# Shorter leads of x and v, and group norm at the head of the last turn of the z stream

## The diff under test

LEAD_X goes from 10 to 6, V_ODD from 7 to 3, V_EVEN from 6 to 2; the points at which the layer norm's parts stand in the steps move with them. GpSimd shifts and scales a group ahead of the normalisation of the group before it. In the last third of the stream the chunk of x is loaded and measured after two tiles instead of four (in its first turn still after four), in the very last turn before all tiles; the group norm follows there, with two tiles' statistics put into its waits, and its scratch lies in another region. The means of the second group of x are taken among the last weight residuals.

```diff
--- before.py
+++ after.py
@@ -44,9 +44,9 @@
 R = 8
 PERIOD = 2 * R
 FIRST = 16
-LEAD_X = 10
-V_ODD = 7
-V_EVEN = 6
+LEAD_X = 6
+V_ODD = 3
+V_EVEN = 2
 AFTER = 2
 
 
@@ -72,6 +72,7 @@
     GRP = 32
     assert NX == T * QT_LOOPS
     BEFORE_X = 4
+    LATE_X = 2
 
     x_rows = x.rearrange("o s (p t) c -> p (o s) (t c)", t=T)
     out_rows = out.rearrange("o s (p t) c -> p (o s) (t c)", t=T)
@@ -132,9 +133,9 @@
                  for reg in (reg_x, reg_z) for i in range(3)]
         lraw = sb("lraw", [P, 512], F32)
         mk = sb("mk", [P, N], F32)
-        tmp = reg_z[:, 0:GRP * NX * 2].rearrange("p (g x) -> p g x", g=GRP)
-
-        gn = reg_z[:, 1024:1024 + 6 * GRP].rearrange("p (a g) -> p a g", a=6)
+        tmp = reg_a[:, 2304:2304 + GRP * NX * 2].rearrange("p (g x) -> p g x", g=GRP)
+
+        gn = reg_a[:, 3072:3072 + 6 * GRP].rearrange("p (a g) -> p a g", a=6)
 
 
         ident = sb("ident", [P, P], F32)
@@ -321,10 +322,10 @@
                 sp.dma_start(xch.rearrange("p n g e -> p (n g e)"), x_flat[:, bass.ds(f, XB * C)])\
                   .then_inc(xc_load, 16)
 
-            def feed(i):
+            def feed(i, before_x):
 
                 for b in range(ITER):
-                    if b == BEFORE_X:
+                    if b == before_x:
                         f, taken = at(i + 1, XB * C), at(i + 1, 1)
                         sp.wait_ge(xst_done, taken)
                         load_chunk(f)
@@ -340,8 +341,10 @@
                 if n == BEFORE_X:
                     load_chunk(0)
                 load_z(n * ZB, n)
-            with sp.Fori(0, T * QT_LOOPS - 1) as i:
-                feed(i)
+            with sp.Fori(0, (T - 1) * QT_LOOPS + 1) as i:
+                feed(i, BEFORE_X)
+            with sp.Fori((T - 1) * QT_LOOPS + 1, T * QT_LOOPS - 1) as i:
+                feed(i, LATE_X)
 
 
             def load_x(row, slot):
@@ -452,7 +455,7 @@
                             divide_std(pool, t - 1, half).then_inc(lg_scaled, 1)
                         pool.wait_ge(lg_scaled, 2 * t)
                     for b in range(ITER):
-                        if last and b == BEFORE_X:
+                        if last and b == 3:
                             pool.wait_ge(zt_pe, 4 * (NB - 3))
                             pool.wait_ge(zst_done, NB - 3)
                             for e in range(2):
@@ -502,21 +505,32 @@
             scale_x(0, 0)
             centre(0, 0)
             shift(0, 1)
+            scale_x(0, 1)
             normalise(0, 0)
-            scale_x(0, 1)
             centre(0, 1)
             normalise(0, 1)
+            residual(0, 0)
+            shift(1, 0)
+            scale_x(1, 0)
             loop_start[0] = 1
-            with pool.Fori(1, NG // 2) as it:
+            with pool.Fori(1, NG // 2 - 1) as it:
                 for e in range(2):
-                    shift(it, e)
-                    scale_x(it, e)
                     centre(it, e)
-                    residual(it - 1, e)
+                    residual(it - 1 + e, 1 - e)
+                    shift(it + e, 1 - e)
+                    scale_x(it + e, 1 - e)
                     normalise(it, e)
             loop_start[0] = 0
-            residual(NG // 2 - 1, 0)
-            residual(NG // 2 - 1, 1)
+            last = NG // 2 - 1
+            centre(last, 0)
+            residual(last - 1, 1)
+            shift(last, 1)
+            scale_x(last, 1)
+            normalise(last, 0)
+            centre(last, 1)
+            residual(last, 0)
+            normalise(last, 1)
+            residual(last, 1)
 
 
         @block.scalar
@@ -581,7 +595,7 @@
                             if b == 6:
                                 weights_hi(t - 1, 0)
                                 weights_hi(t - 1, 1)
-                        if last and b == 6:
+                        if last and b == 3:
                             act.wait_ge(gn_var, 1)
                             act.activation(gn[:, 5, :], gn[:, 4, :], ACT.Sqrt).then_inc(gn_std, 1)
 
@@ -625,11 +639,11 @@
                     act.activation(vh[:, q // 4 % 2, u:u + 2, :].rearrange("p u n -> p (u n)"), ps_vx[i % 2][:, :],
                                    ACT.Copy).then_inc(vh_sb, 1)
 
-                m = ln_group(it, c, {1: -5, 2: 1}, 17)
+                m = ln_group(it, c, {1: -2, 2: 6}, 11)
                 if m:
                     wait(act, ln_centred, it, 2, m + 1)
                     square(m)
-                m = ln_group(it, c, {1: -3, 2: 5}, 13)
+                m = ln_group(it, c, {1: 1, 2: 9}, 7)
                 if m:
                     wait(act, ln_normed, it, 2, m + 1)
                     wait(act, x_pe, it, R, 4 * (m - 1))
@@ -708,12 +722,10 @@
             dve.scalar_tensor_tensor(wo_lo[:, :, :], wo[:, :, :], wscale[:, 2:3], wo_hi[:, :, :],
                                      ALU.mult, ALU.subtract).then_inc(w_ready, 1)
 
-            def group_norm():
+            def group_norm(stats):
 
                 cnt = 2 * NX
                 dve.wait_ge(xst_done, NX)
-                dve.wait_ge(zt_pe, 4 * (NB - 2))
-                dve.wait_ge(zst_done, NB - 2)
                 link(dve.tensor_reduce(gn[:, 0, :], xst3[:, :, :, 1], axis=AX_X, op=ALU.add))
                 link(dve.tensor_scalar(gn[:, 0, :], gn[:, 0, :], 1.0 / cnt, None, ALU.mult))
                 dve.tensor_copy(gn[:, 1, :], gn[:, 0, :]).then_inc(gn_part, 1)
@@ -723,6 +735,7 @@
                 link(dve.tensor_reduce(gn[:, 2, :], tmp, axis=AX_X, op=ALU.add))
                 link(dve.tensor_reduce(gn[:, 3, :], xst3[:, :, :, 2], axis=AX_X, op=ALU.add))
                 link(dve.scalar_tensor_tensor(gn[:, 2, :], gn[:, 2, :], float(XB), gn[:, 3, :], ALU.mult, ALU.add))
+                stats(0)
                 dve.wait_ge(gn_mm, 1)
                 for e in range(2):
                     dve.tensor_copy(gn_mean[:, :].rearrange("p (g e) -> p g e", e=2)[:, :, e], ps_w[1][:, 0:GRP])
@@ -730,6 +743,7 @@
                 link(dve.tensor_tensor(gn[:, 3, :], gn[:, 3, :], gn[:, 3, :], op=ALU.mult))
                 dve.scalar_tensor_tensor(gn[:, 2, :], gn[:, 2, :], 1.0 / (cnt * XB), gn[:, 3, :],
                                          ALU.mult, ALU.add).then_inc(gn_part, 1)
+                stats(1)
                 dve.wait_ge(gn_mm, 2)
                 dve.tensor_scalar(gn[:, 4, :], ps_w[1][:, GRP:2 * GRP], EPS, None, ALU.add).then_inc(gn_var, 1)
                 dve.wait_ge(gn_std, 1)
@@ -800,7 +814,8 @@
                         ins.then_inc(zst_done, 1)
 
                     weave = first and t
-                    for b in range(BEFORE_X):
+                    before_x = 0 if last else LATE_X if t == T - 1 and not first else BEFORE_X
+                    for b in range(before_x):
                         if weave and b == 0:
                             mask_term(t - 1)
                         z_stats(b)
@@ -819,8 +834,8 @@
                             weights_lo((t - 1) * 2 * T + LO_AT.index(g))
                     ins.then_inc(xst_done, 1)
                     if last:
-                        group_norm()
-                    for b in range(BEFORE_X, ITER):
+                        group_norm(z_stats)
+                    for b in range(2 if last else before_x, ITER):
                         if last and b == ITER - 1:
                             mask_term(T - 1)
                         z_stats(b)
@@ -866,8 +881,15 @@
             biased(T - 1, 1)
             normalised(T - 1, 0)
             normalised(T - 1, 1)
-            for w in range(2 * T * (T - 1), 2 * T * T):
+            for n, w in enumerate(range(2 * T * (T - 1), 2 * T * T)):
                 weights_lo(w)
+                if n == 1:
+                    dve.wait_ge(ln_scaled, 2)
+                    mean_of(1, 0)
+                if n == 3:
+                    mean_of(1, 1)
+                    dve.wait_ge(ln_summed, 4)
+                    mean_out()
 
 
             def step(it, c):
@@ -889,20 +911,20 @@
                     wait(dve, g_sb, it, 2 * PERIOD, 2 * c + 2)
                     dve.scalar_tensor_tensor(ps_o[c % 2], ps_o[c % 2], 1.0 / W_SCALE, gate[:, c % 2, :, :],
                                              ALU.mult, ALU.mult).then_inc(gated_sb, 1)
-                m = ln_group(it, c, {1: -8, 2: -2}, 20)
+                m = ln_group(it, c, {1: None, 2: 3}, 14)
                 if m:
                     wait(dve, ln_scaled, it, 2, m + 1)
                     mean_of(m, 0)
-                m = ln_group(it, c, {1: -7, 2: -1}, 19)
+                m = ln_group(it, c, {1: None, 2: 4}, 13)
                 if m:
                     mean_of(m, 1)
                     wait(dve, ln_summed, it, 4, 2 * m + 2)
                     mean_out()
-                m = ln_group(it, c, {1: -5, 2: 1}, 17)
+                m = ln_group(it, c, {1: -2, 2: 6}, 11)
                 if m:
                     wait(dve, ln_squared, it, 2, m + 1)
                     variance_of(0)
```

(11 more changed lines are left out.)

## What the kernel has to compute

```python
xn  = group_norm(x, groups=32)                  # mean and variance over the whole of S, N and 2 channels
zn  = layer_norm(z, gamma_z, beta_z)
w   = softmax(zn @ w_z + b_z + INF * (mask - 1), axis=keys)       # 8 heads, 384 x 384
mn  = layer_norm(xn, gamma_m, beta_m)           # over 64 channels
v   = mn @ w_v + b_v                            # 8 heads x 32
o   = einsum('bhqk,bskhc->bsqhc', w, v)         # the pair-weighted average
g   = sigmoid(mn @ w_g + b_g)
out = x + (o * g) @ w_o + b_o
```

## The kernel as it stood

| what | us |
|---|---|
| median of 3 runs | 3037.58 |
| profiled execution, its time and its span | 3037.72, 3035.9 |
| TensorE busy | 2879.1 (95%) |
| VectorE, ScalarE, GpSimd busy | 2203.5, 1947.0, 1731.7 |
| ScalarE's idle time before the sigmoids (L617), most of it for TensorE | 695.8 (690.9) |
| TensorE busy in 370 to 400 us, in 400 to 460, in 460 to 500 | 1.54, 35.31, 30.43 |
| statistics of one chunk of x, of one z tile (VectorE) | 10.55, 2.74 |
| a group of x from issue to landing | 4.8 |
| one group of 8 steps in the middle (power to power on GpSimd, 1510.17 to 1550.51) | 40.3 |

### Profiler output for the unedited kernel

How to read it: one execution, slowest core, us unless ns; L and a number is a source line. 1 busy time by engine, 2 the same in 40 slices (tenths; PEclk the granted TensorE clock), 3 DMA queues, 4 the chain that set the end, 5 groups by cost and what they waited for, 6 DMA issues and landing times.

```text
span 3035.9 us, 158242 instructions
## 1 busy us (share of the span) xinstructions
PE 2879.1 (95%) x70202; PEld 2069.6 (68%) x70202; DVE 2203.5 (73%) x3533; ACT 1947.0 (64%) x3192; POOL 1731.7 (57%) x624
## 2 busy tenths in 40 slices
PE   7777748999999999999999999999999999999999
PEld 4555526777777777777777777777777777777776
DVE  7999966677777677677777676777776776777765
ACT  4665545666666666666666666666666666666664
POOL 4767665555555655655655655555555555555540
PEclk9988869999999999999999999999999999999999
DMA  8987711221211222212112222212112222212211
GB/s 349 389 329 323 302 42 44 66 62 59 64 55 57 66 66 66 65 56 65 56 58 63 66 66 66 65 55 66 55 55 65 66 66 66 63 58 60 61 35 45
DMA packets 213570, 286.79 MB, mean 94 GB/s; under 512 B 5366, under 2 KB 202104, under 8 KB 202248
## 3 DMA queue, kind: packets, MB, share of 16 engines
q1 hardware_dynamic: 211776, 276.84, 26.7%
q0 software_dynamic: 192, 0.59, 0.1%
q10 hardware_dynamic: 1032, 0.21, 0.0%
HBM read 227.29 MB, written 50.33 MB: 91 GB/s over the span
## 4 chain that ended last, share of the span: by engine, by line
PE 84%; DVE 8%; issue 4%; POOL 2%; ACT 0%; ACTq 0%; DVEq 0%; DMA 0%; POOLq 0%
PE pair L1018 50%; PE pair L1034 11%; PE pair L1049 11%; DVE reg_o L797 4%; PE pair L1073 4%; PE pair L1074 3%; PE pair L1075 3%; PE pair L1061 3%; DVE reg_a L814 2%; DVE reg_g L762 1%; POOL ln_rstd L488 0%; POOL reg_x L478 0%; POOL reg_x L432 0%; POOL reg_x L490 0%; POOL reg_g L306 0%
## 5 line engine op out<-in xcount | busy, mean ns | idle before, releaser
L1018 PE MATMUL pair<-wth,reg_v 128*32 128x384 f16 x24576 | 1680.1, 327 | 9.6 <-DVE reg_g L914 9.6
L617 ACT ACTIVATE reg_g<-pair,wback 128x384 f32<-128x384 f32 x1024 | 594.6, 581 | 695.8 <-PE pair L1034 690.9
L1018 PE MATMUL pair<-reg_w,reg_v 128*32 128x384 f16 x12288 | 1034.2, 326 | 0.0
L1018 PEld LDWEIGHTS pair<-wth,reg_v 128*32 128x32 f16 x24576 | 658.3, 97 | 323.0 <-DVE reg_g L914 9.8
L879 DVE TENSOR_TENSOR reg_v<-pair,reg_v 128x512 f16<-128x512 f32 x768 | 528.2, 688 | 419.3 <-ACT reg_v L625 419.3
L914 DVE TENSOR_TENSOR reg_g<-pair,reg_g 128x768 f16<-128x768 f32 x512 | 488.0, 953 | 123.7 <-ACT reg_g L649 122.5
L649 ACT ACTIVATE reg_g<-pair 128x768 f16<-128x768 f32 x512 | 415.6, 812 | 194.4 <-DVE pair L890 192.0
L488 POOL TENSOR_TENSOR ln_rstd<-ln_var,mhalf 128x24 f32<-128x24 f32 x64 | 268.7, 4199 | 451.1 <-DVE ln_var L844 451.1
L890 DVE SCALAR_TENSOR_TENSOR pair<-pair,reg_g 128x768 f32<-128x768 f32 x512 | 492.6, 962 | 45.6 <-PE pair L1018 39.7
L625 ACT ACTIVATE reg_v<-pair 128x512 f16<-128x512 f32 x768 | 454.7, 592 | 5.2 <-PE pair L1049 5.2
L1018 PEld LDWEIGHTS pair<-reg_w,reg_v 128*32 128x32 f16 x12288 | 329.5, 97 | 115.9 <-issue 0.5
(11 more groups left out here) (136 smaller groups left out, 4107.7 us busy)
## 6 DMA issues: line engine op xcount, KB each, us to landing
reg_v<-in_x SPq DMA_DIRECT2D x12, 4096.0 KB, 12.7
reg_x<-in_x SPq DMA_DIRECT2D x64, 768.0 KB, 4.8
reg_o<-in_x SPq DMA_DIRECT2D x64, 768.0 KB, 4.8
out<-reg_o SPq DMA_DIRECT2D x64, 768.0 KB, 4.3
reg_x<-in_L_conv_z SPq DMA_DIRECT2D x36, 1024.0 KB, 11.6
reg_z<-in_L_conv_z SPq DMA_DIRECT2D x36, 1024.0 KB, 12.2
mk<-in_L_conv_mask POOLq DMA_DIRECT2D x3, 192.0 KB, 2.8
reg_w<-in_L_conv_w_v ACTq DMA_DIRECT2D x1, 64.0 KB
```

Of the source, the lines that this page charges most:

```text
L617: act.activation(gate[:, s % 2, a, :], ps_g[:, 0:N], ACT.Sigmoid, scale=wback[:, 1:2]).then_inc(g_sb, 1)
L1018: last = mm(ps_o[c % 2][32 * j:32 * j + 32, a, :], v[:, b, T * s + k, h * HC:(h + 1) * HC], w[:, k, h, :], start=k == 0 and n == 0, stop=k ...
```

## Measured

The kernel needs nearly the same time, 0.46% more.

The changed kernel takes 3051.28 us (median of 6 runs, 3047.30 to 3053.41) where the kernel before takes 3037.21 (median of 6): ratio 1.0046, 95% interval 1.0036 to 1.0056, so 0.46% slower. The profiled execution took 3053.41 us, its span is 3051.6.

The account below looks back on a forecast made before the run. The prediction took TensorE as the bound from about 490 us on, so only its idle time before the first average counted. Terms -21 + 4 - 8 + 7 = -18 us gave 3019 us, range 3008 to 3030.

Parts of the forecast that it names:

- The shorter leads save 21 us: TensorE from the first turned x to the first average: 10 us estimated instead of 31.6, so 21 us saved.
- work that comes back: TensorE after the first average: two turns and two projections return later at full clock, about 4 us.
- 2 for means: Start of the groups: means taken among the weight residuals cost 2 us more.
- an 8 us stall: After the start: TensorE's 9.6 us stall behind VectorE, waiting for GpSimd's scaled x, should mostly go, saving 8 us.
- TensorE is the bound from 490 us on: From about 490 us TensorE is busy in every slice; its work is neither added to nor removed.
- only the start counts: The change counts only where TensorE idles, between the z stream and the first average.
- The group norm's move costs 5 us: End of z stream: first x loads at 374 us, lands at 379; scale ends near 388, 5 us later.
- VectorE's total up to the last statistics stays: In the z stream, VectorE's total up to the last z statistics was claimed to stay the same.
- The strongest way to slower: Layer norm, finished one step before its turn, holds TensorE 0.5 us in 62 groups: about 3051 us; slower had chance 0.05.

## Looking back

### Why the prediction was wrong

The main cause of the slowdown is that the shorter leads let the load of the next x and the store of finished rows, 768 KB each, go out 0.6 us apart in every group. TensorE then waited 15.3 us on "issue" (for no engine and no buffer), and 58 groups of 8 rows took 25 us longer. With nothing changed but each store two rows later, the changed kernel took 3028.49 us instead of 3051.28; with nothing changed in the old kernel but its load of x held to the store, that one took 3066.60 us instead of 3037.46.

A second loss, the new order at the end of the z stream, is nearly as large. Three parts of the change have a price, each the difference of two kernels' times, and taken in another order, from other kernels, the prices agree within 3 us:

| part | in one order, us | in another order, us |
|---|---|---|
| the shorter leads, load and store kept apart by the later store | 3013.49 - 3037.57 = -24.1 | 3028.49 - 3051.71 = -23.2 |
| load and store meeting | 3034.13 - 3013.49 = +20.6 | 3051.28 - 3028.49 = +22.8 |
| the new end of the z stream and the group norm's place | 3051.28 - 3034.13 = +17.2 | 3051.71 - 3037.46 = +14.3 |

(3037.57 and 3037.46 are the old kernel; 3013.49 and 3034.13 have the leads alone, with the later store and without; 3051.71 has the new z stream alone; 3051.28 and 3028.49 are the changed kernel without the later store and with it.) That the parts add up to about +14 us follows from how they are taken. What the later store does to the old kernel by itself was not run; where it was used, groups last 40.29 to 40.30 us, and the old kernel's last 40.27.

The forecast was 3019 us, -18, with 3008 to 3030 as its range. Without the meeting the changed kernel took 3028.49, inside that range; the 9 us that are left are the second loss.

- *The shorter leads save 21 us, cost 4 in work that comes back and 2 for means, and remove an 8 us stall: -23 us.* As a sum right: -24.1 us when load and store are kept apart. In the changed kernel the first average follows the first turn of x after 10.2 us (forecast 10, before 31.6), and TensorE's 9.6 us stall is gone. The 2 us came by luck: with the leads alone the first turn was 2.6 us later, but from the turning of the last weights to it passed 9.6 us as before; what came in was a second slow mask reduction of VectorE's (3.76 us instead of 0.55).
- *TensorE is the bound from 490 us on, and its work is the same, so only the start counts.* This step failed. The work was the same, but the prediction left out when transfers are issued: a change of the layer norm's place also moved the release of x, and with it a load, onto a store. That is the missing +20.6 us.
- *The group norm's move costs 5 us: the first x is loaded at 374 us, behind the third tile's statistics, then come a shift, a power and a scale on GpSimd.* The path was right, a size on it was not: +14.3 to +17.2 us. The load went out at 382.69 us, 8.7 later than forecast, and from there to the first mean passed 14.9 us (forecast 14). Left out were VectorE's waits ahead of that load: 3.03 and 1.55 us for chunks of x that it now takes up before they have landed, and 5.84 us for the square root, which ScalarE took up only behind its copies of TensorE's next tile and a table load of 1.28 us. The old kernel waited 0.73 and 0.29 us in the group norm, so 9.4 us were new; "VectorE's total up to the last statistics stays" counted its work and none of its waits. The mask's term, 3.30 us instead of 1.16 beside a shift on GpSimd, cost nothing here, since VectorE then waited 3.84 us more for the scaled x. In all the first mean came 14.75 us later than in the old kernel, and the first turn of x 15.4 us later than with the leads alone (430.68 against 415.25).
- *The strongest way to slower: the layer norm's short slack holds TensorE half a microsecond in each of 62 groups, 3051 us.* The time came out to the microsecond, by luck: the reason was wrong. TensorE waited for no other engine in the groups, and with only the stores moved and the layer norm untouched a group went back from 40.70 to 40.30 us.

What is shown by runs is that the meeting of load and store costs the time. That it does so through TensorE's code is read from the trace: waits on issue alone, even in the middle of a group of four like matmuls (one at 1152.01 us, the other three at 1152.72), and blocks of 16 KB on the queue for instructions, one for each 256 instructions of TensorE. All 31 waits end 1.2 to 1.6 us after such a block has landed, and 35 of 494 blocks started over 7 us after the one before, where the old kernel has 3 of 499. The Trainium skill's page "Runtime: NRT & Kernel Launch", section "Instruction fetch mechanics", says that a sequencer fetches the next block of 16 KB by its own DMA queue while it executes the current one, and calls the cost mostly hidden. The trace agrees on the blocks (8 packets, 0.13 MB, in 42 us); hidden it was before, with no such wait in 2400 us, and no longer with two transfers at once. How the DMA engines share their time between code and data is open: in the old kernel with load and store joined, a third transfer of 768 KB right behind the two added 10.1 us and not the 145 that were expected if code came last.

### What to carry to other kernels

TensorE's code, here one long straight line, draws on the DMA engines all the time (16 KB every 4.7 us), so spread transfers out even where the mean traffic is small (60 GB/s between 1500 and 2000 us after the change): waits on "issue" that end just after a late block on the queue for instructions are the sign. When a change moves the point at which a buffer comes free, look up what the queue that refills it will issue next to it. And when a busy engine (VectorE, 97% between 100 and 200 us) is said to keep its total, go through the waits of each new position in its list: three of them put the first load of x 8.7 us behind the forecast here.

### What was not expected of the hardware

- A burst of 1.5 MB in 5.3 to 8.0 us (median 6.6) cost TensorE 0.2 to 1.1 us at a time, behind 16 KB blocks of its code that came up to 8.55 us after the one before (7.48 at most in the old kernel), in 25 of some 60 groups; the same bytes in three single transfers cost nothing that shows (no wait in 2400 us before).
- VectorE and GpSimd slow each other where their work overlaps, as in these rows after the change:

```profile
404.13 3.65 DVE L776 CUSTOM_DVE_ANT_0 reg_g<-reg_g,mk 128x384 f32<-128x384 f32 x1
...
407.72 3.76 DVE L776 CUSTOM_DVE_ANT_0 reg_g<-reg_g,mk 128x384 f32<-128x384 f32 x1
...
411.41 0.55 DVE L776 CUSTOM_DVE_ANT_0 reg_g<-reg_g,mk 128x384 f32<-128x384 f32 x1
```

```profile
402.44 4.93 POOL L435 TENSOR_TENSOR reg_x<-reg_x,gn_mean 128x1536 f32<-128x1536 f32 x1
407.45 3.61 POOL L481 TENSOR_TENSOR reg_x<-reg_x,gn_rstd 128x1536 f32<-128x1536 f32 x1
```

Beside GpSimd's shift (402.44 to 407.37 us) and scale (407.45 to 411.06) the first two mask reductions on VectorE took 3.65 and 3.76 us, the third 0.55. Each of the two ended 0.4 us after the operation beside it (407.78 and 411.48 us), as if it had waited for its end. The old kernel paid this once (3.65), the changed one twice, because its second scale now follows the shift at once. The Trainium skill's "GPSIMD Engine Reference", section "1. Specifications", has the two share their way into SBUF, with contention for VectorE's instructions that read two inputs there; these reductions read the logits and the mask, and the trace agrees with 3.65 and 3.76 us against 0.55.
